# A two-layer transformer kernel: the first row of maxima queued ahead of stack copies, and eight buffers for returning expert rows read by GpSimd

## What was changed

In attention, SyncE copies the row of maxima for q = 0 ahead of the stack copies for q = 2 and 3 (not ahead of their max stacks), and GpSimd issues the constant rows before its first work. In the last phase there are eight buffers, three of them in the place of expert weights that are no longer used. GpSimd reads the groups, four ahead, and adds the shared part of the last tile of each group itself. VectorE adds the other three in another form of instruction. The mixing begins one pair of tiles later, and groups 4 to 7 are mixed after the last tile. One semaphore, on which nothing waits, is shared by the three phases.

```diff
 # attention, SyncE
-        for g in range(2):
-            sp.wait_ge(mrows_done, 4 * (g + 1))
-            max_stack_loads(0, g, True)
-            stack_loads(0, g, True)
+        sp.wait_ge(mrows_done, 4)
+        max_stack_loads(0, 0, True)
+        stack_loads(0, 0, True)
+        sp.wait_ge(mrows_done, 8)
+        max_stack_loads(0, 1, True)
         sp.wait_ge(rows_in, 64)
         mrow_load(0, 0)
+        stack_loads(0, 1, True)
 # attention, GpSimd
+        for e in range(2):
+            pool.dma_start(ks[side(e):side(e) + RB, :, :], a["k_rows"][e]).then_inc(rows_in, 16)
+            pool.dma_start(qs[side(e):side(e) + RB, :, :], a["q_rows"][e]).then_inc(rows_in, 16)
         x_low(0)
         for w in range(2):
             split(0, w, True)
-        for e in range(2):
-            pool.dma_start(ks[side(e):side(e) + RB, :, :], a["k_rows"][e]).then_inc(rows_in, 16)
-            pool.dma_start(qs[side(e):side(e) + RB, :, :], a["q_rows"][e]).then_inc(rows_in, 16)
 # experts, buffers
-    got = [in_x3[:, s] for s in range(SLOTS - 1)] + [in_io]
+    in_w1 = w1[:, 0:6].rearrange("p (s e) c f -> p s (e c f)", s=3).rearrange("p s (t k d) -> p s t k d", t=GROUP, k=TOP)
+    got = [in_x3[:, s] for s in range(4)] + [in_io] + [in_w1[:, s] for s in range(3)]
 # experts, SyncE: the reads leave
-        got_load(0)
         for p in range(R1P + 2, PAIRS - 1):
             loads(p, False, False, ROUTED)
-        for g in range(1, SLOTS):
-            got_load(g)
         for g in range(TT // GROUP):
             result_store(g)
-            if g + SLOTS < TT // GROUP:
-                got_load(g + SLOTS)
 # experts, GpSimd
+        def got_load(g):
+            if g >= 4:
+                pool.wait_ge(got_in[g % 4], 16)
+            pool.dma_start(got[g], pairs_of_rows[:, GROUP * g:GROUP * g + GROUP]).then_inc(got_in[g % 4], 16)
+
+        pool.wait_ge(acc_ready, 1)
+        pool.wait_ge(y_free, HEAD + ROUTED)
+        for par in range(2):
+            pool.wait_ge(y_out[par], 16 * (ROUTED // 2))
+        for g in range(4):
+            got_load(g)
         for g in range(TT // GROUP):
-            rows = got[g % SLOTS]
-            pool.wait_ge(slot_moved[g % SLOTS], 32 * (g // SLOTS) + 16)
+            pool.wait_ge(got_in[g % 4], 16 * (g // 4 + 1))
+            if g + 4 < TT // GROUP:
+                got_load(g + 4)
             for t in range(GROUP):
-                pool.tensor_tensor(rows[:, t, 0, :], rows[:, t, 0, :], rows[:, t, 1, :], ALU.add).then_inc(mixed0, 1)
+                i = GROUP * g + t
+                pool.tensor_tensor(got[g][:, t, 0, :], got[g][:, t, 0, :], got[g][:, t, 1, :], ALU.add).then_inc(mixed0, 1)
+                if t == GROUP - 1:
+                    pool.wait_ge(mixed0, i + 1)
+                    pool.wait_ge(y_free, HEAD + ROUTED + max(0, i + 1 - HEAD))
+                    pool.tensor_tensor(got[g][:, t, 0, :], got[g][:, t, 0, :], acc[:, i, :], ALU.add).then_inc(mixed_last, 1)
 # experts, ScalarE
-                if q > R1P + 1:
-                    normalise_group(2 * (p - (R1P + 2)) + par)
-            if q > R1P:
-                inverse_std(p - (R1P + 1))
+                if q > R1P + 2:
+                    normalise_group(2 * (p - (R1P + 3)) + par)
+            if q > R1P + 1:
+                inverse_std(p - (R1P + 2))
 # experts, VectorE
-            for t in range(GROUP):
+            for t in range(GROUP - 1):
                 i = GROUP * g + t
-                y = got[g % SLOTS][:, t, 0, :]
+                y = got[g][:, t, 0, :]
                 dve.wait_ge(mixed0, i + 1)
-                dve.tensor_tensor(y, y, acc[:, i, :], ALU.add).then_inc(mixed, 1)
+                dve.scalar_tensor_tensor(y, y, 1.0, acc[:, i, :], ALU.mult, ALU.add).then_inc(mixed, 1)
...
-                if q > R1P:
-                    g = 2 * (p - (R1P + 1)) + par
-                    if q == PAIRS:
-                        dve.wait_ge(y_free, TILES - 1 + par)
+                if R1P + 1 < q < PAIRS:
+                    g = 2 * (p - (R1P + 2)) + par
                     if g and par == 0:
                         shifts(g // 2 - 1)
                     mix_group(g)
                     group_statistics(g)
             if q == PAIRS:
+                dve.wait_ge(y_free, TILES)
+                for g in range(2 * (PAIRS - (R1P + 2)), TT // GROUP):
+                    mix_group(g)
+                    if g % 2 == 0:
+                        shifts(g // 2 - 1)
+                    group_statistics(g)
                 shifts(TT // GROUP // 2 - 1)
```

More of the change, by code:

```diff
@@ L59, with attention_phase @@
          + [(1, u, "max", e) for u in range(2, UNITS) for e in range(2)])
-def attention_phase(nc, ctx, block_ctx, a, ident, arena, io, o_dram, rec_dram, slots_dram, zero_done):
+def attention_phase(nc, ctx, block_ctx, a, ident, waits_carried, arena, io, o_dram, rec_dram, slots_dram, zero_done):
     def sb(name, shape, dt):
@@ L137, in attention_phase @@
     rec_out = sem("rec_out")
-    waits_carried = sem("waits_carried")
     mtable = probs[:, 1, :, :].rearrange("p a b -> p (a b)")[:, 0:2 * L + 2 * NQ]
@@ L784, with middle_phase @@
              ("blocks", P + H // KC), ("lane", E1))
-def middle_phase(nc, ctx, block_ctx, a, ident, arena, io, o_dram, rec_dram, x3_dram, gates_all, picks, loads_behind):
+def middle_phase(nc, ctx, block_ctx, a, ident, waits_carried, arena, io, o_dram, rec_dram, x3_dram, gates_all, picks, loads_behind):
     def sb(name, shape, dt=F32):
@@ L854, in middle_phase @@
     x3_out = sem("m_x3_out")
-    waits_carried = sem("m_waits_carried")
     x2hi_done = sem("m_x2hi_done")
@@ L1419 @@
 ROW_W = D + TAG
-SLOTS = 5
 TILES = TT + ROUTED
@@ L1424, with expert_phase @@
 GROUP = 4
-def expert_phase(nc, ctx, block_ctx, a, ident, arena, io, w1, w2, gates_all, picks, x3_dram, slots_dram, y_dram, zero_done, w_in,
+def expert_phase(nc, ctx, block_ctx, a, ident, waits_carried, arena, io, w1, w2, gates_all, picks, x3_dram, slots_dram, y_dram, zero_done, w_in,
                  below, tile_no, sort_in, out):
@@ L1464, in expert_phase @@
     yrow = sb("yrow", [P, 2, D])
-    in_x3 = x3[:, :, :].rearrange("p i d -> p (i d)")[:, 0:(SLOTS - 1) * GROUP * TOP * D].rearrange(
-        "p (s t k d) -> p s t k d", s=SLOTS - 1, t=GROUP, k=TOP)
+    in_x3 = x3[:, :, :].rearrange("p i d -> p (i d)")[:, 0:4 * GROUP * TOP * D].rearrange(
+        "p (s t k d) -> p s t k d", s=4, t=GROUP, k=TOP)
     in_io = io[:, 0:2, :].rearrange("p a (t k d) -> p (a t) k d", k=TOP, d=D)
-    got = [in_x3[:, s] for s in range(SLOTS - 1)] + [in_io]
+    in_w1 = w1[:, 0:6].rearrange("p (s e) c f -> p s (e c f)", s=3).rearrange("p s (t k d) -> p s t k d", t=GROUP, k=TOP)
+    got = [in_x3[:, s] for s in range(4)] + [in_io] + [in_w1[:, s] for s in range(3)]
     stats = sb("stats3", [P, GROUP, 6])
@@ L1504, in expert_phase @@
     y_half = sem("e_y_half")
+    result_out = sem("e_result_out")
     y_out = [sem(f"e_y_out{p}") for p in range(2)]
-    slot_moved = [sem(f"e_slot_moved{s}") for s in range(SLOTS)]
+    got_in = [sem(f"e_got_in{s}") for s in range(4)]
+    mixed_last = sem("e_mixed_last")
     dest_done = sem("e_dest_done")
@@ L1518, in expert_phase @@
     result_done = sem("e_result_done")
-    waits_carried = sem("e_waits_carried")
     block = block_ctx.enter_context(nc.Block())
@@ L1602, in loads @@
                     x_load(par, x3_dram[bass.ds((n - base) * P, P), :])
[L1604 to L1610, removed]
         def result_store(g):
             sp.wait_ge(result_done, g + 1)
-            sp.dma_start(out[g].rearrange("t p d -> p t d"), got[g % SLOTS][:, :, 0, :]).then_inc(slot_moved[g % SLOTS], 16)
+            sp.dma_start(out[g].rearrange("t p d -> p t d"), got[g][:, :, 0, :]).then_inc(result_out, 16)
         def head_loads(p):
@@ L1640, in _ @@
         loads(R1P + 1, False, False, ROUTED)
[L1641 to L1644, removed]
-        got_load(0)
         for p in range(R1P + 2, PAIRS - 1):
             loads(p, False, False, ROUTED)
-        for g in range(1, SLOTS):
-            got_load(g)
         for g in range(TT // GROUP):
             result_store(g)
-            if g + SLOTS < TT // GROUP:
-                got_load(g + SLOTS)
-        for s in range(SLOTS):
-            sp.wait_ge(slot_moved[s], 32 * len(range(s, TT // GROUP, SLOTS)))
+        sp.wait_ge(result_out, 16 * (TT // GROUP))
     @block.gpsimd
@@ L1692, in _ @@
                                     yrow[:, n % 2, :], None).then_inc(y_out[n % 2], 16)
+        pairs_of_rows = y_dram[SPARE * P:, :].rearrange("(i p k) d -> p i k d", p=P, k=TOP)
+        def got_load(g):
[8 more added lines that the diff above has]
+            got_load(g)
         for g in range(TT // GROUP):
-            rows = got[g % SLOTS]
-            pool.wait_ge(slot_moved[g % SLOTS], 32 * (g // SLOTS) + 16)
+            pool.wait_ge(got_in[g % 4], 16 * (g // 4 + 1))
+            if g + 4 < TT // GROUP:
+                got_load(g + 4)
             for t in range(GROUP):
```

(40 more changed lines are left out.)

## What the kernel has to compute

```python
x = layernorm(x + attention(x))          # x is (8, 512, 256), 16 heads of 16, ALiBi bias on the scores
x = layernorm(x + lora_experts(x))       # base + shared + routed low-rank experts, 2 of 6 per token
x = layernorm(x + linear_attention(x))   # elu(q)+1, elu(k)+1, sums over tokens, projection
x = layernorm(x + expert_ffn(x))         # the last stage, below

def attention(x):
    scores = q @ k.T / sqrt(16) + slopes * -abs(pos_q - pos_k)
    return softmax(scores) @ v @ Wout + bout

def expert_ffn(x):                       # 4096 tokens, 8 experts, 256 -> 512 -> 256
    weights = top_2(softmax(x @ router_w + router_b))
    shared = gelu(x @ sw1 + sb1) @ sw2 + sb2
    h1 = gelu(x @ rw1[e] + rb1[e])       # for the two experts of a token
    return shared + sum(weights[e] * (h1 @ rw2[e] + rb2[e]))
```

## Where the time went without the edit

| what | before |
|---|---|
| median of 3 runs | 1317.98 us |
| the profiled execution: its own time, its span | 1323.38 us, 1321.8 us |
| TensorE busy, matmul | 1164.3 us (88%) |
| VectorE busy | 799.5 us (60%) |
| ScalarE busy | 573.5 us (43%) |
| GpSimd busy | 478.1 us (36%) |
| mean DMA rate | 110 GB/s |

### Profiler output for the unedited kernel

How to read it: one execution, slowest core, us unless ns; L and a number is a source line. 1 busy time by engine, 2 the same in 40 slices (tenths; PEclk the granted TensorE clock), 3 DMA queues, 4 the chain that set the end, 5 groups by cost and what they waited for, 6 DMA issues and landing times. The chain is left out here.

```text
span 1321.8 us, 24092 instructions
## 1 busy us (share of the span) xinstructions
PE 1164.3 (88%) x6708; PEld 795.1 (60%) x6709; DVE 799.5 (60%) x2003; ACT 573.5 (43%) x898; POOL 478.1 (36%) x447
## 2 busy tenths in 40 slices
PE   4599999999989993799999996769999999999963
PEld 3255555555555542688888875546666666666642
DVE  4577788787877842578888773623444444444465
ACT  3065676676766681132222321223333333333346
POOL 5044445454444444333333110377122222222252
PEclk8598999999999996899999997789999999999987
DMA  7945967869687673522322111483112222222255
GB/s 152 117 70 113 148 127 141 148 127 148 126 140 140 121 161 123 160 74 85 89 78 73 35 54 59 141 289 133 40 54 65 65 65 66 65 64 64 68 204 194
DMA packets 84957, 144.89 MB, mean 110 GB/s; under 512 B 13280, under 2 KB 44128, under 8 KB 84464
## 3 DMA queue, kind: packets, MB, share of 16 engines
q1 hardware_dynamic: 72880, 106.38, 38.2%
q0 software_dynamic: 12032, 37.97, 8.9%
HBM read 66.04 MB, written 44.44 MB: 84 GB/s over the span
## 5 line engine op out<-in xcount | busy, mean ns | idle before, releaser
L629 DVE TENSOR_REDUCE mx<-ps_ring 128x1 f32<-128x512 f32 x512 | 325.5, 685 | 94.9 <-PE ps_ring L485 90.3
L585 ACT ACTIVATE probs<-ps_sc 128x1024 f32<-128x1024 f32 x256 | 255.1, 1024 | 155.1 <-PE ps_sc L463 94.5
L485 PE MATMUL ps_ring<-km,qm 48*128 48x512 f32 x512 | 204.5, 480 | 26.7 <-DMA km<-qkhi 16.2
L1715 PE MATMUL ps_up<-expert_w,xT 128*128 (+1 forms) x416 | 200.1, 604 | 6.7 <-ACT xT L1778 6.7
L1731 PE MATMUL ps_y<-expert_w,hT 128*128 (+1 forms) x832 | 202.0, 387 | 3.1 <-ACT hT L1790 3.1
L463 PE MATMUL ps_sc<-qs,ks 64*128 64x256 f32 x1024 | 169.5, 307 | 18.2 <-DMA qs<-mneg 17.1
L485 PEld LDWEIGHTS ps_ring<-km,qm 48*128 48x128 f32 x512 | 98.7, 194 | 139.6 <-DVE mx L629 77.4
L378 POOL TENSOR_TENSOR probs<-probs,near_exp 128x512 f32<-128x512 f32 x96 | 122.6, 1280 | 150.6 <-ACT probs L585 150.6
L1731 PEld LDWEIGHTS ps_y<-expert_w,hT 128*128 128x128 f32 x832 | 153.9, 195 | 21.2 <-ACT hT L1790 3.6
L1691 POOL DMA_INDIRECT routed_scratch<-yrow,dest x72 | 69.1, 959 | 257.9 <-DVE dest L1916 195.4
L447 PE MATMUL ps_o<-probs,v 128*32 128x512 f32 x1024 | 138.1, 611 | 1.6 <-POOL probs L378 1.5
(11 more groups left out here) (227 smaller groups left out, 1704.4 us busy)
## 6 DMA issues: line engine op xcount, KB each, us to landing
slots_scratch<-blank POOLq DMA_DIRECT2D x24, 387.0 KB, 4.2
xrow<-slots_scratch SPq DMA_DIRECT2D x72, 129.0 KB, 2.1
qs<-qkhi SPq DMA_DIRECT2D x64, 128.0 KB, 6.1
ks<-qkhi SPq DMA_DIRECT2D x64, 128.0 KB, 6.5
o_scratch<-oT SPq DMA_DIRECT2D x32, 256.0 KB, 3.5
expert_w<-in_rw_dram POOLq DMA_DIRECT2D x16, 512.0 KB, 4.8
x_all<-routed_scratch SPq DMA_DIRECT2D x7, 1024.0 KB, 6.0
xS<-in_xT_dram SPq DMA_DIRECT2D x8, 512.0 KB, 3.3
```

Source lines behind the costliest of these rows:

```text
L485: pe.matmul(ps_ring[:, bank, :], qm[side(e):side(e) + SUB + HD, 2 * q + jj, P * qt:P * qt + P], km[side(e):side(e) + SUB + HD, 2 * q + jj, ...
L585: act.activation(probs[:, kt, f, :], ps_sc[:, 2 * f:2 * f + 2, :].rearrange("p a b -> p (a b)"), ACT.Exp).then_inc(exp_done, 1)
L629: dve.tensor_reduce(mx[:, q % 2, c:c + 1], ps_ring[:, bank, :], AX.X, ALU.max, negate=True).then_inc(mx_done, 1)
L1715: m = pe.matmul(ps_up[:, par, :], xT[:, k, :], w1[:, e, k, :], start=k == 0, stop=k == KC - 1)
```

## Expected

The prediction took the queue of small SBUF-to-SBUF copies to bound the start and GpSimd, once its buffer wait was gone, the end. Gains of 11 us and 10 us led to 1297 us, 8 times in 10 between 1287 and 1307.

## Measured

Change in run time: -1.0%.

The kernel after the change takes 1306.62 us, the median of 6 runs (1299.67 to 1311.43), against 1319.01 us for the kernel before in its 6 runs beside them (1315.38 to 1324.27). The ratio is 0.990 with a 95% interval of 0.988 to 0.9919: 12.4 us faster, between 10.7 and 15.8. The profiled execution is the fastest of the six, 1299.67 us with a span of 1298.0 us. So the two traces are 23.8 us apart, twice what the medians say. The table splits this by four points that both traces have.

A forecast was written before the change was run, and what follows sets the result against it.

The forecast's parts named there:

- The next batch's x caps the gain at the start: Start of attention: x stays behind the stack copies, ScalarE needs it at the third unit; gain 11 us instead of 20.
- the wait of 11.56 us for the row of maxima: Start: TensorE's wait behind twelve stack copies; with the row ahead of them, first scores start up to 12 us earlier.
- The estimate of 8 us for that 1 MB: Start: constant rows (1 MB) leave the crowded stretch, worth 8 us at 119 GB/s; issuing costs GpSimd some 0.7 us each.
- The gain of 10 us at the end: Last phase: eight buffers remove GpSimd's second wait (6.01 us); its groups end near 1301 us against 1311.1.
- GpSimd then binds: Last phase, after the buffer wait goes: GpSimd's adds set the time, five adds taking 4.0 us per group.
- the remaining 10.7 us to the end: Last phase: the time behind GpSimd's adds stays 10.7 us, so the gain there is 10 us.
- The sum for GpSimd: Last phase: eight groups, some 4.6 us each with the read's issue, from about 1265.9 end near 1301 us.
- The way to a slower kernel: GpSimd's eight large reads take 3 us each to issue, early rows delay first weights: 1324 us; slower by over 0.3%: 0.03.

## Looking back

### Why the prediction was right in its direction and too large at the end

The main cause of the measured 12.4 us is the early issue of the constant rows. Alone, on the kernel before, it brought the time to 1308.78 us (ratio 0.9912, interval 0.9885 to 0.9939). This can't be told from the ratio of the whole change (0.990, interval 0.988 to 0.9919). The first attention output came 9.4 us earlier with it, and 10.4 us earlier in the trace of the whole change.

- **The next batch's x caps the gain at the start: right.** It was said that the next batch's x, which stays behind the stack copies, would cap the gain at 11 us in place of 20. The trace after shows 15.8 us at the first scores and 10.4 us at the first output, with ScalarE waiting 3.86 us for x in between. With the row of maxima put ahead alone, the scores started 10.9 us earlier, ScalarE waited 8.51 us for x, and the first output came 1.4 us earlier.
- **The share of the two parts of the start wasn't worked out, and the row's place was taken for a pure gain.** The prediction began with the wait of 11.56 us for the row of maxima, as if the row's place took it away. With the constant rows issued early and the row left where it was, the wait fell to 1.26 us. It was the constant rows that mattered: they leave the crowded stretch, and by 28 us the DMA engines have moved 5.1 MB in place of 4.4. The estimate of 8 us for that 1 MB is near the 9.4 us that it brought. The row's place has a price that was not counted: SyncE waits for the row before it issues the last twelve copies and x. In the kernel after SyncE issued nothing from 29.9 to 40.0 us, and from 40 to 42 us the busy share of the DMA engines fell to 0.57, where it was 1.09 before. In another trace with both parts SyncE issued nothing from 32.6 to 44.7 us, and the first output came at 82.3 us, 4.0 us later than with the constant rows alone at nearly the same landing of the identity matrix.
- **The early rows slow the loads beside them.** With GpSimd issuing the constant rows early, SyncE's identity matrix took 16.7 us from issue to landing in place of 6.2. The Trainium skill, DMA: Bandwidth & Descriptors, section "Issuing engines are not separate DMA queues", says that transfers started by any engine run on the same 16 DMA engines and interleave. The trace agrees.
- **The gain of 10 us at the end: wrong in size.** It was some 4 us: with the new end of the last phase alone (buffers, reads, adds and mixing as in the change) the kernel took 1314.5 us (ratio 0.9968, interval 0.9939 to 0.9996, so 0.5 to 8 us). The stretch from the last scatter to the end took 58.7 to 60.8 us in the traces with that end, 62.3 to 64.8 with the old one. Eight buffers alone, all else in the old order, took 1315.78 us and 60.2 us for the stretch, so the rest of the new end added nothing that shows.
- **The step that failed is "GpSimd then binds", with the remaining 10.7 us to the end kept.** GpSimd's part was even a little shorter than said, 33.2 us from first to last add in place of 35. But its first add came 11.2 us after the scatter, where before it was 8.9; 1.3 us of this pass between the landing of the first group and the first add, where GpSimd issues its fifth read. And from its last add to the end 14.3 us passed. With four of its adds left out it finished 3.3 us earlier and the stretch to the end stayed as it was (58.9 us against 58.7).
- **The sum for GpSimd was loose.** Eight groups at the stated 4.6 us from 1265.9 would end at 1302.7, which is a gain of 8 us; the stated 1301 needs half of the groups without a read's issue.
- **What stands in its place is the last tile.** VectorE mixes groups 4 to 7, and hands ScalarE the numbers for groups 2 and 3, only after the last tile's addition. From there to the end four traces with this end took 22.4 to 24.4 us, wherever GpSimd was. In the kernel after these 24.4 us are 3.3 us until ScalarE starts, 17.8 us of ScalarE with some 2 us of waits in them, and 3.3 us of the last store. Three times eight tiles of normalising (4.04 us each) and two table loads (1.28 us each) are some 15 of the 24 us. With one add less on VectorE in each of these groups, the stretch was 1 to 2 us shorter, in one trace.
- **The table load.** The load at 1288.49 us took 1.28 us, and the next function follows at 1289.79. The Trainium skill, ScalarE: Activation LUTs, section "What ACT_TABLE_LOAD costs", gives about 1283 ns for a load, and a drain beside it that makes 2.66 us. The trace agrees on the load but shows no drain here, and the measurement decides.
- **The way to a slower kernel didn't come about.** Each read's issue took GpSimd 0.77 us, not 3. The early rows did delay the identity matrix: in the trace after not beyond the landing of the max stacks, but with the constant rows alone the maxima started at 31.27 us in place of 27.75. The kernel was faster even so.
- **The sum.** The first output comes at 77.3, 79.0 and 82.3 us in three traces with both parts of the start, and at 87.7, 88.0 and 88.8 us in three with neither: 8.6 us on average, so the 10.4 us of the one trace are its best case. With some 4 us at the end this makes 12.6, by the measured 12.4. The prediction counted 11 and 10 us, some 2 us too many at the start and 6 at the end. Its 1297 us was too low, and that the median of 1306.62 us still lies inside the upper bound of 1307, by 0.4 us, is owed to the width of the range and not to its terms. One profiled execution of 1299.67 us seems to bear out the 1297, but 6.2 us of its gain lie in the middle phase, where nothing was changed.

How far another order of ScalarE's and VectorE's work would shorten the 22 to 24 us behind the last tile stays open, as no run moved their order. So does what the row's place costs or gives in the whole change: the evidence for a loss is one pair of traces. Putting the row ahead alone, with the constant rows still in the queue, gained 2.6 to 9 us by the clock and 1.4 us at the first output; the rest of that trace's difference is spread over stretches that it leaves as they were.

### What to carry to other kernels

When a wait at the head of a queue is cut, look at what else stands in that queue: here moving the awaited transfer forward gave 1.4 us at the first output of an 11 us wait, and moving 1 MB out of the crowded stretch gave 9.4. Look also at the engine that issues: a wait moved forward in its program holds back all transfers behind it, and once the queue is no longer full, that time is lost. A term "this engine then binds" should be followed to the end through the orders of the engines behind it; a group that waits for the last tile costs the same however early its data are there.

### What the runs showed that was not expected

- Four transfers of constant rows, 256 KB each, raised the busy share of the DMA engines in the first 16 us from 0.59 to 0.96 while the rate stayed (193 and 191 GB/s), and slowed others' transfers twofold and more (the 64 KB identity matrix from 6.2 to 16.7 us, a 256 KB weight from 5.6 to 15.1 us).
- The last tile's eight matmuls took 1.99 us in the trace of the kernel after, at a granted clock of 1.00 (2.4 GHz), and 3.68 us with the new end alone, at 0.57 (1287 to 1291 us), so mostly at 1.2 GHz. Both stood behind a wait for ScalarE (3.01 and 2.39 us). This is 1.7 of the 2.7 us by which the last tile came later there.
- VectorE's three adds of a group took 2.15 to 2.75 us while GpSimd was adding beside them and 1.06 us when GpSimd was done (group 7 of the kernel after), so moving adds between these two engines saves less than the count says.
